# A two-layer graph, attention and expert kernel: engine order of the prologue, the head loop and the tail, and the shared expert first

**Trace summary.** How to read it: one execution, slowest core, us unless ns; L and a number is a source line. 1 busy time by engine, 2 the same in 40 slices (tenths; PEclk the granted TensorE clock), 3 DMA queues, 4 the chain that set the end, 5 groups by cost and what they waited for, 6 DMA issues and landing times.

```text
span 648.4 us, 9344 instructions
## 1 busy us (share of the span) xinstructions
PE 616.1 (95%) x3503; PEld 521.5 (80%) x3503; DVE 535.2 (83%) x508; ACT 426.7 (66%) x418; POOL 7.6 (1%) x17
## 2 busy tenths in 40 slices
PE   7887999998899999999999999999999999999897
PEld 5676888887867888888888888888888887996564
DVE  6996999998888888888888888888888885675774
ACT  5656888886757666776677667766776771361463
POOL 1000000000000000000000000000000000000000
PEclk9999999999999999999999999999999999999999
DMA  8993989897856999999999999999999994574000
GB/s 348 417 427 141 394 355 364 353 364 312 335 210 236 385 361 374 353 373 362 362 374 351 364 366 353 370 360 378 349 356 380 345 386 197 195 246 189 1 2 26
DMA packets 22496, 201.18 MB, mean 310 GB/s; under 512 B 2757, under 2 KB 3141, under 8 KB 7882
## 3 DMA queue, kind: packets, MB, share of 16 engines
q1 hardware_dynamic: 22474, 200.89, 79.9%
HBM read 200.48 MB, written 0.39 MB: 310 GB/s over the span
## 4 chain that ended last, share of the span: by engine, by line
PE 64%; DVE 18%; ACT 10%; issue 5%; DMA 2%; POOL 0%; ACTq 0%; SPq 0%; DVEq 0%
PE ps L1223 17%; PE ps L1224 17%; PE ps L1225 17%; DVE wlo L759 7%; ACT whi L451 7%; DVE wlo L817 3%; PE ps L1535 3%; DMA raw<-stream_d 2%; PE ps L1470 2%; PE ps L1642 1%; PE ps L1650 1%; PE ps L1659 1%; DVE yb L924 1%; PE ps L1278 1%; ACT whi L457 1%
## 5 line engine op out<-in xcount | busy, mean ns | idle before, releaser
L759 DVE TENSOR_TENSOR wlo<-raw,whi 128x3072 fp32r<-128x3072 f32 (+2 forms) x107 | 347.7, 3251 | 52.1 <-ACT whi L451 51.5
L451 ACT ACTIVATE whi<-raw 128x3072 fp32r<-128x3072 f32 (+2 forms) x107 | 287.5, 2688 | 58.5 <-PE ps L1225 58.5
L1223 PE MATMUL ps<-whi,xTh 128*128 128x512 f32 (+2 forms) x470 | 183.8, 391 | 4.3 <-DVE wlo L759 1.7
L1224 PE MATMUL ps<-wlo,xTh 128*128 128x512 f32 (+2 forms) x470 | 178.1, 379 | 0.0
L1225 PE MATMUL ps<-whi,xTl 128*128 128x512 f32 (+2 forms) x470 | 178.0, 379 | 0.0
L1223 PEld LDWEIGHTS ps<-whi,xTh 128*128 128x128 f32 x470 | 88.3, 188 | 22.6 <-DVE wlo L817 2.7
L1225 PEld LDWEIGHTS ps<-whi,xTl 128*128 128x128 f32 x470 | 88.3, 188 | 18.1
L1223 PE MATMUL ps<-whi,oTh 128*128 128x384 f32 x292 | 99.7, 341 | 2.8 <-DVE oTl L930 2.1
L1224 PEld LDWEIGHTS ps<-wlo,xTh 128*128 128x128 f32 x470 | 88.3, 188 | 15.9
L1224 PE MATMUL ps<-wlo,oTh 128*128 128x384 f32 x292 | 98.1, 336 | 0.0
L1225 PE MATMUL ps<-whi,oTl 128*128 128x384 f32 x292 | 98.1, 336 | 0.0
(11 more groups left out here) (273 smaller groups left out, 500.8 us busy)
## 6 DMA issues: line engine op xcount, KB each, us to landing
raw<-stream_d SPq DMA_DIRECT2D x111, 1536.0 KB, 8.4
raw<-stream_d SPq DMA_DIRECT2D x18, 768.0 KB, 12.2
hTs<-rows_d SPq DMA_DIRECT2D x4, 384.0 KB, 10.5
gqm<-rows_d SPq DMA_DIRECT2D x4, 384.0 KB, 11.0
raw<-stream_d SPq DMA_DIRECT2D x1, 1472.5 KB, 5.9
raw<-stream_d SPq DMA_DIRECT2D x1, 1280.0 KB, 7.1
pa<-rows_d SPq DMA_DIRECT2D x3, 384.0 KB, 11.7
gz<-rows_d SPq DMA_DIRECT2D x3, 384.0 KB, 12.0
```

What stands on the lines that cost most here:

```text
L451: nc.scalar.activation(whi[:, k % S, 0:n], raw[:, k % R, 0:n], ACT.Copy).then_inc(hi_ready, 1)
L759: V.tensor_tensor(wlo[:, k % S, 0:n], raw[:, k % R, 0:n], whi[:, k % S, 0:n].bitcast(F32), ALU.subtract).then_inc(lo_ready, 1)
L1223: mm(out, sh, wh, start=first, stop=False, skip_group_check=shared)
L1224: mm(out, sh, wl, start=False, stop=False, skip_group_check=shared)
```

**Starting point.**

- time, median of 3 runs: 650.1 us (lowest 649.92)
- profiled execution: its own time, its span: 650.18 us, 648.4 us
- TensorE matmul busy: 616.1 us, 95%
- TensorE weight load busy: 521.5 us, 80%
- VectorE busy: 535.2 us, 83%
- ScalarE busy: 426.7 us, 66%
- memory traffic: 201.18 MB, mean 310 GB/s

**Task.**

```python
xn = _layernorm(x)
x = x + gnn0(xn) + mix0(xn)          # gnn0: 8 heads, h = xn @ W1[:, head]; softmax over edges;
                                     # out = alpha @ h; elu; out @ W2; one more attention
# mix0: qkv = xn @ Wqkv.T; softmax over rows of q.w_q, of (gq*k).w_k; (gk*v) @ Wp.T + bp + q
# expert layer 0, xf = _layernorm(x)
scores = softmax(xf @ w_router.T)
_, top_idx = top_k(scores + expert_bias, 2)
comb = normalized top scores at top_idx, else 0          # (128, 8)
routed = sum over e: comb[:, e] * (silu(xf @ Wg[e].T) * (xf @ Wu[e].T)) @ Wd[e].T
x = x + routed + (silu(xf @ sg.T) * (xf @ su.T)) @ sd.T  # shared expert
# layer 1 (gnn1, linear attention, gathered small experts): not touched
```

**Change tried.** The first chunk is loaded and split in three pieces in place of two halves, and the input in two halves; chunks 32 and 33 get their low parts in halves. In the prologue and the tail, single operations change place in the lists of ScalarE, VectorE and TensorE. In the head step VectorE does the scores ahead of the low part of the step's third chunk, ScalarE the exponential ahead of the rounding of the next chunk, and the rounding for the next step ahead of the rounding of the ELU's output; the spread of the source scores goes in between the products of an up chunk (`between`). The shared expert comes first in the stream, its three weights of 1.0 are the first three columns of `comb`, and the router's selection is done in two parts during the first two expert steps, which are now written out ahead of the loop. Some `keep_busy` counts change.

```diff
-HALVED = (0, 1, 2, 3, 5, 7)
+HALVED = (1, 2, 3, 5, 7)
+PIECE = 1024
+LO_HALVED = HALVED + (FFN0, FFN0 + 1)
...
# SyncE
-            sp.dma_start(xres[:], x_d).then_inc(x_in, 16)
-            load_halves(0)
+            for half in range(2):
+                sp.dma_start(xres[:, half * HALF:(half + 1) * HALF], x_d[:, half * HALF:(half + 1) * HALF]).then_inc(x_in[half], 16)
+            for i in range(3):
+                sp.dma_start(raw[:, 0, i * PIECE:(i + 1) * PIECE], stream_d[0, :, i * PIECE:(i + 1) * PIECE]).then_inc(
+                    pieces_in[i] if i < 2 else landed[0], 16)
...
# ScalarE, prologue
-            hi_half(0, 0)
+            hi_piece(0)
             xT_hi(1)
-            hi_half(0, 1)
+            hi_piece(1)
+            hi_piece(2)
...
             hi_halves(5)
+            qkv_copy(3, 3)
             mix_softmax(2)
-            qkv_copy(3, 3)
             his(6)
+            hi_half(7, 0)
+            qkv_copy(4, 7)
             act.wait_ge(mix_pe, 2)
             copy(mixa, ps[:, 5, 256:268], mix_act)
-            qkv_copy(4, 7)
-            hi_halves(7)
+            hi_half(7, 1)
             h_copy(0, 0, 0, used, 6)
             his(8)
             h_copy(0, 0, 1, used, 7)
+            his(9)
             hT_copy(0)
             mix_softmax(6)
-            his(9)
             act.wait_ge(mix_pe, 5)
             copy(mixa, ps[:, 5, 256:268], mix_act)
             h_copy(1, 1, 0, used, 8)
+            # first half of chunk 10 rounded here
             soft_exp(1)
-            his(10)
             h_copy(1, 1, 1, used, 9)
+            # second half of chunk 10 rounded here
             AT_copy(1)
             hT_copy(1)
             elu_exp(1)
+            hi(11, 11, landed_at(11), n=WHOLE)
             o_hi(1, 0, split=False)
...
# ScalarE, head step
-                hi(c + 2, k + 2, land(k + 2), n=WHOLE)
                 h_copy(h, d, 0, used, c + 1)
+                soft_exp(h)
                 hi(c + 3, k + 3, land(k + 3))
-                soft_exp(h)
                 h_copy(h, d, 1, hb_out, h - 1)
                 AT_copy(h)
                 if not last:
                     hi(c + 4, k + 4, land(k + 4))
                 elu_exp(h)
+                if not last:
+                    hi(c + 5, k + 5, land(k + 5), n=WHOLE)
                 o_hi(h, c + 3, split=split)
...
             elu_exp(8)
+            his(30)
             o_hi(8, 1, o6_used)
-            his(30)
...
+            his(35)
             silu(0, 0, 33)
-            his(35)
...
# VectorE, prologue (low parts of chunks 2, 3, 5, 7 also moved, half by half)
             head_scores()
+            los(4)
             dve.wait_ge(count_out, 1)
             V.tensor_tensor(cnt[:], ps[:, 4, 0:P], ident[:], ALU.add).then_inc(cnt_ready, 1)
+            mix_max(1)
+            lo_half(5, 0)
             dve.wait_ge(cnt_ready, 1)
-            los(4)
-            mix_max(1)
             mix_norm(1)
-            lo_halves(5)
+            lo_half(5, 1)
...
             head_scores()
+            lo_half(7, 1)
+            mix_max(4)
             los(8)
+            mix_norm(3)
...
             alpha_diag(0)
-            mix_max(4)
-            mix_norm(3)
-            los(9)
+            lo_part(9, 0)
             scores(1, ps[:, 4, P:2 * P], zt1, al[:, 1:2])
             mix_weigh(4, qkv[:, D:2 * D]).then_inc(mix_dve, 1)
             weights(1, zt1)
-            los(10)
+            lo_part(9, 1).then_inc(lo_ready, 1)
...
+            los(10)
             elu(1)
...
# VectorE, head step
+                scores(h, ps[:, 4, P:2 * P], zt1, al[:, 1:2])
                 lo(c + 2, k + 2, n=WHOLE)
-                scores(h, ps[:, 4, P:2 * P], zt1, al[:, 1:2])
                 weights(h, zt1)
                 lo(c + 3, k + 3)
...
# VectorE, start of the expert layer
-            los(32)
+            lo_half(FFN0, 0)
             residual(0, F_out, 1)
             layernorm(2)
             xT_lo(2)
-            los(33)
-            los(34)
+            lo_half(FFN0, 1)
+            lo_halves(FFN0 + 1)
...
+            link(V.memset(comb[:, 0:3], 1.0))
+            los(34)
+            # router_top(), router_weights(): the 14 operations that stood here, in two functions
...
+            fstep(1, 34, 1, 34)
+            router_top()
+            fstep(2, 37, 0, 37)
+            router_weights()
-            with dve.Fori(1, FS - 2, 2) as j:
+            with dve.Fori(3, FS - 2, 2) as j:
...
# TensorE
+                    if between and t == KD - 1:
+                        between()
...
-            to_columns(3)
-            halves_up(5, 512, 0)
+            halves_up(5, 512, 0, between=lambda: to_columns(3))
...
-            alphas(0)
-            halves_up(7, 512, 0)
+            halves_up(7, 512, 0, between=lambda: alphas(0))
...
+            total(8)
             A_transpose(1)
-            total(8)
             h_transpose(1, 1)
             aggregate(0, 0)
-            keep_busy(4, 0)
...
-                up_chunk(c, k, 512, 0)
-                src_spread(h - 1, h)
+                up_chunk(c, k, 512, 0, between=lambda: src_spread(h - 1, h))
...
             aggregate(7, 1)
+            pe.wait_ge(mix_dve, 10)
+            bias((0, 1), 0, 2, first=True)
...
-            bias((0, 1), 0, 2)
             A_transpose(9)
-            keep_busy(2, 7)
+            keep_busy(4, 7)
...
             keep_busy(14, 7)
             transpose6(xn, 2)
-            keep_busy(14, 7)
+            keep_busy(8, 7)
...
-            up_chunk(FFN0 + 1, FFN0 + 1, 512, 2)
+            halves_up(FFN0 + 1, 512, 2)
...
+            fstep(1, 34, 1, 34)
+            fstep(2, 37, 0, 37)
-            with pe.Fori(1, FS - 2, 2) as j:
+            with pe.Fori(3, FS - 2, 2) as j:
...
# host: order of the experts in the stream
-    for e in range(9):
+    for i, e in enumerate((8, *range(8))):
```

More of the change, by code:

```diff
@@ L183, in build @@
         used = sem("used")
-        x_in = sem("x_in")
+        x_in = [sem("x_in_first"), sem("x_in_second")]
         first_in = {c: sem(f"first_in{c}") for c in HALVED}
+        pieces_in = [sem("pieces_in0"), sem("pieces_in1")]
+        pieces_hi = sem("pieces_hi")
+        pieces_lo = sem("pieces_lo")
         first_hi = sem("first_hi")
@@ L537, in hi_halves, with hi_piece @@
                 hi_half(c, 1)
-            hi_half(0, 0)
+            def hi_piece(i):
+                if i < 2:
+                    act.wait_ge(pieces_in[i], 16)
+                else:
+                    act.wait_ge(landed[0], 16)
+                a = slice(i * PIECE, (i + 1) * PIECE)
+                copy(whi[:, 0, a], raw[:, 0, a], pieces_hi if i < 2 else hi_ready)
+            hi_piece(0)
             xT_hi(1)
-            hi_half(0, 1)
+            hi_piece(1)
+            hi_piece(2)
             hi_halves(1)
@@ L565, in _ @@
             h_copy(1, 1, 0, used, 8)
+            act.wait_ge(landed[10 % R], landed_at(10))
+            nc.scalar.activation(whi[:, 10 % S, halves2[0]], raw[:, 10 % R, halves2[0]], ACT.Copy)
             soft_exp(1)
-            his(10)
             h_copy(1, 1, 1, used, 9)
+            copy(whi[:, 10 % S, halves2[1]], raw[:, 10 % R, halves2[1]], hi_ready)
             AT_copy(1)
@@ L644, in fstep @@
                     hi(c + 4, k + 4, land(k + 4))
-            with act.Fori(1, FS - 2, 2) as j:
+            fstep(1, 34, 1, 34, landed_at)
+            fstep(2, 37, 0, 37, landed_at)
+            with act.Fori(3, FS - 2, 2) as j:
                 for d in range(2):
@@ L806, in add_bias, with lo_part @@
                                 xres[:].rearrange("p (a n) -> p a n", a=2), ALU.add).then_inc(bias_added, 1)
-            dve.wait_ge(x_in, 16)
+            dve.wait_ge(x_in[0], 16)
             stats_half(0)
+            dve.wait_ge(x_in[1], 16)
             link(stats_half(1))
             layernorm(1)
+            def lo_part(c, half):
+                dve.wait_ge(hi_ready, c + 1)
+                a = slice(half * (SLOT // 2), (half + 1) * (SLOT // 2))
+                return V.tensor_tensor(wlo[:, c % S, a], raw[:, c % R, a], whi[:, c % S, a].bitcast(F32), ALU.subtract)
             def lo_half(c, half):
-                dve.wait_ge(hi_ready if half else first_hi, c + 1 if half else HALVED.index(c) + 1)
+                if c in HALVED and not half:
+                    dve.wait_ge(first_hi, HALVED.index(c) + 1)
+                else:
+                    dve.wait_ge(hi_ready, c + 1)
                 a = slice(half * (SLOT // 2), (half + 1) * (SLOT // 2))
@@ L823, in lo_halves, with lo_piece @@
                 lo_half(c, 1)
-            lo_half(0, 0)
+            def lo_piece(i):
+                if i < 2:
+                    dve.wait_ge(pieces_hi, i + 1)
+                else:
+                    dve.wait_ge(hi_ready, 1)
+                a = slice(i * PIECE, (i + 1) * PIECE)
+                V.tensor_tensor(wlo[:, 0, a], raw[:, 0, a], whi[:, 0, a].bitcast(F32),
+                                ALU.subtract).then_inc(pieces_lo if i < 2 else lo_ready, 1)
```

(64 more changed lines are left out.)

**Estimate beforehand.** The prediction took TensorE to bound the kernel from about 230 us on, with gains only ahead of the expert steps: 3.5 + 1.5 + 3 + 2 + 1 + 1 = 12 us, so 638 us, between 629 and 646.

**Outcome.** The edit saved 0.87% of the run time.

The changed kernel takes 644.74 us (644.01 to 645.81, 4 runs) where the kernel before takes 650.39 us: ratio 0.9913, 95% interval [0.9898, 0.9928]. One of the four runs of the kernel before took 1226.28 us; the other three have a median of 650.1 us, so the change is worth 5.4 to 5.65 us, where 12 us were forecast. The profiled execution took 644.01 us with a span of 642.2 us, 6.2 us under the span before.

A forecast was written before the change was run, and what follows sets the result against it.

The forecast's parts named there:

- start: Start of the kernel: thirds in place of halves of the first chunk shorten landing, rounding and subtraction, about 1.5 us of 4.3.
- tail: Tail of the heads: 2 us of the 3.7 us that TensorE is idle in the two late stretches.
- router: Ahead of the expert steps: router's selection off the way and the rounding ahead of the first SiLU, 1 us.
- filler: Gaps of TensorE ahead of the expert steps: fewer filler products, 1 us.
- End of the prologue: Prologue's end, 50 to 60 us, where DMA is at 0.27 because buffers come free late: about 3 us.
- Head loop: Head loop: scores and exponential ahead of VectorE's low part, so the weights follow it directly; 0.6 us in six steps, 3.5 us.
- the way to slower: Layer norm or prologue's end: fewer filler products lower the granted clock, unrolled steps and in-order waits cost too; about 655 us.

**Why the prediction was wrong in size and right in direction.**

The main cause of the outcome: TensorE no longer waits for VectorE's attention weights. Those waits fell from 7.2 to 0.3 us, 3.1 us of them at the end of the prologue and the rest in the loop. With the old head step put back alone the kernel took 647.28 us, and with the old end of the prologue alone 648.28 us, against 644.74 us as changed and 650.4 us before. The two places, 2.5 and 3.5 us, carry the gain. The forecast of 12 us failed in its sum: it took idle time of TensorE in the start and the tail as if the change would remove it, and of the 5.5 us priced there (start 1.5, tail 2, router 1, filler 1) about 0.4 came.

- End of the prologue, forecast 3 us: the size was right, the reason was not, so this hit is in part luck. The forecast took the stretch as one where buffers come free late. What TensorE waited for, 3.1 us ahead of the first attention transpose, was the weights, a wait that the forecast had counted among the loop's seven. VectorE made them at 55.85 us behind a whole low part of 3.36 us, which itself waited 2.19 us for ScalarE; it now makes them at 53.46 us behind half of that low part, and TensorE does four products of the additive attention in the time left. That reading is from the traces. The lead at the head loop's first step is 3.9 us, with four filler products (0.4 us) gone as well; 0.6 us of it goes again in the loop's first step.
- Head loop, forecast 3.5 us as six times 0.6: the mechanism was right and the count was off. Five steps gave 0.65 us each (the lead rises from 2.9 to 6.1 us), but the first step lost 1.0. With the old head step put back it still lost 0.6, so that much comes from the changed prologue. The other 0.4 comes from the new order: the spread of the source scores, now inside an up chunk, waits 1.35 us for VectorE, and VectorE had stood idle 1.88 us for ScalarE, which rounds a chunk (2.23 us) ahead of the ELU's output. The lead grows by 2.2 us net.
- Start, forecast 1.5 us: nothing. The first product came 1.3 us earlier, the fourth chunk 1.2 us later, and at 50.3 us both kernels stand at the same product (50.33 and 50.30 us). With the old start put back alone the kernel took 644.25 us, the same, and its fourth chunk began at 26.81 us, as late as in the changed kernel, so the pieces are not what made that chunk late. An earlier first product is worth nothing where VectorE (9.97 of 10 us) and memory (share 1.02) are full behind it; which of the two sets the pace was not separated, and the memory share, 1.01 or 1.02 from 10 to 50 us in both kernels, points to memory.
- Tail, router and filler, forecast 4 us: 0.4 us net to the expert steps, where the lead is 6.5 against 6.1 us at the loop's end (and 6.2 at the end of the span; what loses 0.3 there is open). The tail first lost 2.1 us. 1.6 us of that is the clock, which was granted at 1.2 GHz for 3.4 us from 153.4 us on; with filler products in the gap ahead of it, it stayed at 2.4 GHz, the stretch took 13.12 in place of 14.69 us, and the kernel took 642.58 us. The other 0.5 us and what was won back are read from the traces and were not tried by themselves: the bias products (1.55 us) now stand ahead of chunk 28, where TensorE waited 0.73 us before, which costs 0.7 us (0.2 come back ahead of chunk 29), and no longer stand after chunk 31, where the lead rises from 4.1 to 5.7 us; a shorter wait for the layer norm (1.06 in place of 1.39 us) and six fewer filler products behind it gave 0.7 us more.
- Router's selection, 1 us of those 4: 0.0. The lead is 6.5 us on either side. Before, ScalarE was the longer way: its table load (1.28 us), the SiLU and the rounding ran while VectorE selected. After, VectorE waits 1.63 us for that same SiLU, which now stands behind the rounding, and the low part that TensorE needs stands behind this wait in VectorE's list. TensorE's gap was 0.78 us and is 0.74.

The last point in the changed kernel's timeline, ScalarE, VectorE and TensorE in turn:

```profile
194.92 1.28 ACT L651 ACT_TABLE_LOAD   x1
196.22 0.60 ACT L651 ACTIVATE hsb<-ps 128x512 f32<-128x512 f32 x1
```

```profile
196.85 0.75 DVE L1105 SCALAR_TENSOR_TENSOR gz<-hsb,stat,ps 128x512 f32<-128x512 f32 x1 [1.63 <-ACT hsb L651]
197.51 6.62 DVE L784 TENSOR_TENSOR wlo<-raw,whi 128x3072 fp32r<-128x3072 f32 x2
```

```profile
200.92 0.50 PE L1284 MATMUL ps<-whi,xTh 128*128 128x512 f32 x1 [0.74 <-DVE wlo L784]
```

The rounding of the chunk whose low part begins at 197.51 us had ended at 194.9 us, ahead of the table load; the low part ahead of the wait for the SiLU was not tried. The Trainium skill's page "TensorE: Matmul & The Clock Gate", in the section on the array's architecture, says that ScalarE and VectorE take their instructions strictly in order; the trace agrees: the low part, whose input was there at 194.9 us, did not start before the operation that waited 1.63 us.

The forecast also named a fall of the clock as the way to slower, at the layer norm or at the prologue's end, where filler was taken out. It came at neither place in the profiled execution, but behind the head loop, where no filler was taken out, and at a price of 1.6 us, not of a slower kernel. What in the changed history lets the clock fall after the same two gaps (1.73 and 0.47 us) that left it at 2.4 GHz before stays open. In their one profiled execution each, the kernels with the old start or the old head step alone had the fall in this place too (0.83 in the window from 150 to 160 us), the one with the old end of the prologue did not.

**What to carry to other kernels.**

Price an idle gap by what ends it after the change, not by its length: a gap that VectorE, ScalarE and memory all nearly fill does not shrink when one of them is moved. In a loop, take the first step apart from the others, since the engines come to it from other work: here a rounding of 2.23 us on ScalarE, harmless in the next two steps, held up VectorE and through it TensorE in the first. And when a reorder shifts work around a gap of TensorE, look at the granted clock in short windows behind that gap; here 20 products that nobody reads brought 2.2 us, about as much as the reordered loop.

**What the runs showed of the hardware.**

The clock fell to half for 3.4 us after 2.2 us of idleness in two pieces, with two products, 0.49 us together, between them, and cost 1.57 us; the same two pieces in the kernel before left it at 2.4 GHz. With 20 filler products in the two gaps it did not fall. The Trainium skill's page "TensorE: Matmul & The Clock Gate", section "Terms", takes the time at the lower clock times the share of pulses withheld as the price; by that it would be an estimated 1.7 us, and the trace comes near it, with 1.57 us. Such falls came in other places too: one profiled execution of the kernel with the old end of the prologue had its mean clock at 0.989, with 0.85 and 0.81 in the windows from 40 to 60 us, and the kernel before had means from 0.989 to 1.0 in its 19 runs on that chip (649.47 to 655.1 us).
